# Two half-height contractions in turn: heads in 32-row blocks, queries spread into padded slots on chip

### What is the reference?

```python
x = x + tanh(g_xattn) * xattn(layernorm(x), ctx)      # below
x = x + tanh(g_ffn) * ffn(layernorm(x))               # 8 experts, top 2, 128 -> 512 -> 128

def xattn(x, cross_input, ...):                       # 16 heads of 8 columns
    q, k, v = heads(x @ Wq + bq), heads(x @ Wk + bk), heads(x @ Wv + bv)
    y = softmax(causal(q @ k.T * scale)) @ v          # 256 own keys
    qc = heads(x @ Wcq + bcq)
    kc, vc = heads(cross_input @ Wck + bck), heads(cross_input @ Wcv + bcv)
    y = y + softmax(qc @ kc.T * scale) @ vc           # 1601 context keys
    return merge(y) @ Wp + bp
```

### What was edited?

A head now takes a block of 32 rows: its 8 columns times 3 parts, in every fourth row the key rows of ones, which for two of eight such rows meet the high and low part of the shift. Heads 0 and 1 lie in rows 0 to 63, heads 2 and 3 in rows 64 to 127. Units and scores contract only the 64 rows of their head's half, and are issued with halves alternating (heads 0, 2, then 1, 3). The queries are no longer stored to DRAM: three DMAs per group spread their parts over the rows of one tile, and GpSimd (for the first group's cross queries VectorE) multiplies it with a mask of one column per head into the four slots. The turned shift is a 128 by 128 tile, stored to eight rows. The raw expert weights share the tile of the context.

```diff
-HEAD_ROWS = 3 * D
-SHIFT = GROUP * HEAD_ROWS
+HEAD_ROWS = 4 * D
+SHIFT, SHIFT_STEP = 3, 16
+HALF = P // 2
+HEAD_AT = (0, 2, 1, 3)
...
-    UNITS = [("cross", qt, i, kc) for i in range(GROUP) for qt in range(2) for kc in range(QUARTERS)]
+    UNITS = [("cross", qt, i, kc) for pair in (HEAD_AT[0:2], HEAD_AT[2:4]) for qt in range(2) for kc in range(QUARTERS) for i in pair]
...
+    def half_of(i):
+        return slice(i // 2 * HALF, (i // 2 + 1) * HALF)
...
+            def load_query_rows(n, kinds, done):
 
                 b, g = divmod(n, GROUPS)
...
+                rows = slice(g * GROUP * D, (g + 1) * GROUP * D)
+                for a, part in enumerate(QUERY_PARTS):
+                    sp.dma_start(q_rows[a:P:4, kinds, :].bitcast(F32), q_parts[rows, b, part, kinds, :].bitcast(F32)).then_inc(done, DMA)
...
-                dst = q[n % QSLOTS][SHIFT:SHIFT + 2, :, :, :].bitcast(F32).rearrange("p i s n -> p (i s n)")
...
+                dst = q[n % QSLOTS][SHIFT:P:SHIFT_STEP, :, :, :].bitcast(F32).rearrange("p i s n -> p (i s n)")
+                sp.dma_start(dst, shift_t[:, :].bitcast(F32)).then_inc(shift_in, DMA)
...
+                out = [score_banks[score_bank(GROUP * s + k)] for k in (first, first + 1)]
+                q_k = [q[n % QSLOTS][half_of(i), i, :, :] for i in pair]
+                k_k = [kx[half_of(i), g, :] for i in pair]
                 if d < STEPS - 2:
                     for c in range(PAIR):
                         k0 = T + (PAIR * d + c) * P
-                        mm = pe.matmul(out[:, c * T:(c + 1) * T], kx[:, g, k0:k0 + P], q_i[:, CROSS, :], start=True, stop=True)
+                        for j in range(2):
+                            mm = pe.matmul(out[j][:, c * T:(c + 1) * T], k_k[j][:, k0:k0 + P], q_k[j][:, CROSS, :], start=True, stop=True)
+                            if c == PAIR - 1:
+                                mm.then_inc(scores_ready, 1)
...
-                rows = slice(0, P if n == 0 else SHIFT)
                 out, q_n = ps_a[:, number % BANKS, :], q[n % QSLOTS]
                 if kind == "cross":
                     width, k0 = (QW, T + kc * QW) if kc < QUARTERS - 1 else (LAST_W, KEYS - LAST_W)
-                    mm = pe.matmul(out[:, 0:width], q_n[rows, i, CROSS, qt * P:(qt + 1) * P], kx[rows, g, k0:k0 + width],
+                    mm = pe.matmul(out[:, 0:width], q_n[half_of(i), i, CROSS, qt * P:(qt + 1) * P], kx[half_of(i), g, k0:k0 + width],
                                    start=True, stop=True)
...
             for k in range(GROUP):
-                scores(0, k)
                 unit(1, EARLY - GROUP + k)
+                if k % 2 == 1:
+                    scores(0, k - 1)
...
-                    if s + 1 < ALL:
-                        scores(s + 1, k)
+                    if s + 1 < ALL and k % 2 == 1:
+                        scores(s + 1, k - 1)
...
+            for i in HEAD_AT:
+                nc.vector.tensor_scalar(q[0][:, i, CROSS, :], q_rows[:, CROSS, :].bitcast(F32), head_mask[:, i:i + 1], None,
+                                        ALU.mult).then_inc(first_spread, 1)
...
+            def spread_queries(n):
...
+                if n >= QSLOTS:
+                    pool.wait_ge(scores_ready, GROUP * STEPS * (n - QSLOTS + 1))
+                kinds = slice(SELF if n == 0 else CROSS, SELF + 1)
+                for i in range(GROUP):
+                    a = nc.gpsimd.tensor_scalar(q[n % QSLOTS][:, i, kinds, :], q_rows[:, kinds, :].bitcast(F32),
+                                                head_mask[:, i:i + 1], None, ALU.mult)
+                a.then_inc(spread_done, 1)
...
+            spread_queries(1)
+            spread_queries(2)
             split_weights(0)
             for n in range(NG):
                 mask_probs(n)
+                if n + QSLOTS < NG:
+                    spread_queries(n + QSLOTS)
```

More of the change, by code:

```diff
@@ L45, in join_stats, with layer @@
     nc.vector.tensor_tensor(var_eps, joined[:, :, 3], joined[:, :, 4], ALU.add).then_inc(eps_done, 1)
-def layer(nc, x, ctx_t, w, q_rows, k_rows, gate_rows, out):
+def layer(nc, x, ctx_t, w, k_rows, gate_rows, out):
     B = x.shape[0]
@@ L108, in parts_no @@
         return b * M + m if e == 1 else B * M + (e - HALVED) * M + m
-    UNITS = [("cross", qt, i, kc) for i in range(GROUP) for qt in range(2) for kc in range(QUARTERS)]
+    UNITS = [("cross", qt, i, kc) for pair in (HEAD_AT[0:2], HEAD_AT[2:4]) for qt in range(2) for kc in range(QUARTERS) for i in pair]
     UNITS += [("self", qt, i, 0) for qt in range(2) for i in (0, 2)]
     NU = len(UNITS)
-    HEAD_UNITS = 2 * QUARTERS
+    FIRST_UNIT_OF = {UNITS.index(("cross", 0, i, 0)): k for k, i in enumerate(HEAD_AT)}
+    def half_of(i):
+        return slice(i // 2 * HALF, (i // 2 + 1) * HALF)
     UNITS_AHEAD = [5, 3, 4, 5, 4, 5, 5, 5]
@@ L184, in layer @@
         neg_max = sb("neg_max", [P, GROUP, 2, 2])
-        shift = sb("shift", [P, 2, GROUP * 4], F32R)
-        shift_t = sb("shift_t", [2 * GROUP * 4, P], F32R)
+        shift = sb("shift", [P, GROUP * 36], F32R)
+        shift_t = sb("shift_t", [P, P], F32R)
+        q_rows, head_mask = sb("q_rows", [P, 2, T], F32R), sb("head_mask", [P, GROUP])
         probs = sb("probs", [P, 2, GROUP, PAIR * T])
@@ L190, in layer @@
         y_tok, y_t = sb("y_tok", [P, B, 2, C]), sb("y_t", [P, T])
-        w_raw = sb("w_raw", [P, w["ffn_w"].shape[2]])
+        w_raw = ctx_in[:, 0:w["ffn_w"].shape[2]]
         ps_s = psum("ps_s", [P, BANKS, 512])
@@ L249, in layer @@
         idents_zero, idents_set, mask_set = sem("idents_zero"), sem("idents_set"), sem("mask_set")
-        half_set, q_zeroed, ones_set, pads_set, v_ones_set = (
-            sem("half_set"), sem("q_zeroed"), sem("ones_set"), sem("pads_set"), sem("v_ones_set"))
+        half_set, head_mask_set, ones_set, pads_set, v_ones_set = (
+            sem("half_set"), sem("head_mask_set"), sem("ones_set"), sem("pads_set"), sem("v_ones_set"))
         y_zeroed, rows_zeroed = sem("y_zeroed"), sem("rows_zeroed")
@@ L260, in layer @@
         kx_in = [sem(f"kx{g}_in") for g in range(GROUPS)]
-        q_in = [sem(f"q_slot{n}_in") for n in range(QSLOTS)]
+        q_rows_zeroed, shift_zeroed = sem("q_rows_zeroed"), sem("shift_zeroed")
+        cross_rows_in, own_rows_in, rows_in = sem("cross_rows_in"), sem("own_rows_in"), sem("rows_in")
+        first_spread, spread_done = sem("first_spread"), sem("spread_done")
         later_hi, later_lo, later_k_stored = sem("later_hi"), sem("later_lo"), sem("later_k_stored")
-        cross_q_stored, own_q_stored, later_q_stored = sem("cross_q_stored"), sem("own_q_stored"), sem("later_q_stored")
-        first_q_in, first_own_in = [sem(f"first_q{i}_in") for i in range(GROUP)], sem("first_own_in")
+        first_own_in = sem("first_own_in")
         unit_ready, unit_reduced = sem("unit_ready"), sem("unit_reduced")
@@ L321, in load_later_keys @@
                 for a, part in enumerate(KEY_PARTS):
-                    sp.dma_start(kx[a:SHIFT:3, g, 0:KEYS].bitcast(F32), k_rows[rows, part, :]).then_inc(kx_in[g], DMA)
+                    sp.dma_start(kx[a:P:4, g, 0:KEYS].bitcast(F32), k_rows[rows, part, :]).then_inc(kx_in[g], DMA)
             def load_keys(g, cols, done):
@@ L329, in load_keys @@
                         sp.wait_ge(ck_lo, NCK)
[L330 to L338, removed]
@@ L340, in load_head_queries @@
-            def load_head_queries(n, i, kinds, done):
+                    if a == 0:
+                        sp.wait_ge(ones_set, g + 1)
+                    sp.dma_start(kx[a:P:4, g, cols].bitcast(F32), k_parts[rows, part, cols]).then_inc(done, DMA)
+            def load_query_rows(n, kinds, done):
                 b, g = divmod(n, GROUPS)
[L343 to L346, removed]
+                rows = slice(g * GROUP * D, (g + 1) * GROUP * D)
+                for a, part in enumerate(QUERY_PARTS):
+                    sp.dma_start(q_rows[a:P:4, kinds, :].bitcast(F32), q_parts[rows, b, part, kinds, :].bitcast(F32)).then_inc(done, DMA)
@@ L348, in load_queries @@
             def load_queries(n):
[L350 to L359, removed]
+                sp.wait_ge(spread_done, n)
@@ L361, in store_shift @@
+                if n == 1:
+                    sp.wait_ge(first_spread, GROUP)
+                if n == GROUPS:
+                    sp.wait_ge(later_lo, 1)
+                load_query_rows(n, slice(0, 2), rows_in)
             def store_shift(n):
                 sp.wait_ge(shift_t_done, n + 1)
-                dst = q[n % QSLOTS][SHIFT:SHIFT + 2, :, :, :].bitcast(F32).rearrange("p i s n -> p (i s n)")
+                dst = q[n % QSLOTS][SHIFT:P:SHIFT_STEP, :, :, :].bitcast(F32).rearrange("p i s n -> p (i s n)")
@@ L365, in store_shift @@
                 sp.dma_start(dst, shift_t[:, :].bitcast(F32)).then_inc(shift_in, DMA)
             def load_weights(e):
-                if e >= 1:
+                if e == 0:
+                    sp.wait_ge(ck_ps, B * NCK)
```

(91 more changed lines are left out.)

### What did one profiled run look like?

One profiled execution on the slowest core, in us unless ns is written; L12 is line 12 of the kernel. 1 busy time (PEld: TensorE's weight loads), 2 busy tenths in 40 slices (PEclk: granted clock), 3 DMA queues, 4 the chain that ended last, 5 costly groups with the idle time before them and its releaser, 6 DMA issues.

```text
span 300.4 us, 5797 instructions; the slowest of 8 cores (295.1 to 300.4 us)
## 1 busy us (share of the span) xinstructions
PE 281.6 (94%) x2246; PEld 209.4 (70%) x2246; DVE 210.2 (70%) x468; ACT 190.4 (63%) x390; POOL 76.8 (26%) x96
## 2 busy tenths in 40 slices
PE   8977979999999999999999999999899889979994
PEld 3564858677776777767777767777566689858882
DVE  5455897888888888887888988888110264738875
ACT  1532425656765866766776676677598837986880
POOL 5496400201401221040040240240140160004421
PEclk9995995999999999999999999999999968999998
DMA  5175878203201500600600510200220000062001
GB/s 126 43 172 157 189 140 174 81 1 122 85 0 44 154 2 2 193 3 0 195 1 2 144 53 2 72 2 1 74 70 2 0 2 0 5 166 115 0 2 35
DMA packets 9138, 19.76 MB, mean 66 GB/s; under 512 B 1803, under 2 KB 4588, under 8 KB 9110
## 3 DMA queue, kind: packets, MB, share of 16 engines
q1 hardware_dynamic: 9110, 19.39, 24.7%
HBM read 12.62 MB, written 3.75 MB: 55 GB/s over the span
## 4 chain that ended last, share of the span: by engine, by line
PE 75%; DVE 9%; DMA 7%; ACT 4%; SPq 2%; issue 1%; POOL 0%; DVEq 0%; ACTq 0%; POOLq 0%
PE ps_a L505 18%; PE ps_y L540 16%; PE ps_s L470 12%; DVE max_x L977 4%; PE ps_m L470 3%; PE ps_a L628 2%; PE ps_a L629 2%; PE ps_a L632 2%; PE ps_m L695 2%; ACT probs L814 2%; DMA q<-gate_rows 2%; PE ps_s L661 2%; PE ps_a L513 2%; PE ps_s L658 2%; PE ps_s L659 2%; DMA q_rows<-q_parts 2%
## 5 line engine op out<-in xcount | busy, mean ns | idle before, releaser
L977 DVE TENSOR_REDUCE max_x<-ps_a 128x1 f32<-128x400 f32 (+1 forms) x256 | 129.2, 566 | 29.6 <-PE ps_a L505 29.1
L814 ACT ACTIVATE probs<-ps_s 128x512 f32<-128x512 f32 (+1 forms) x209 | 105.4, 564 | 58.2 <-PE ps_s L470 41.6
L505 PE MATMUL ps_a<-kx,q 96*128 96x400 f32 (+3 forms) x256 | 99.6, 404 | 4.3 <-DMA q<-q_rows 2.2
L505 PEld LDWEIGHTS ps_a<-kx,q 96*128 96x128 f32 (+1 forms) x256 | 50.4, 198 | 31.0 <-DVE max_x L977 19.0
L470 PE MATMUL ps_s<-q,kx 128*128 128x256 f32 x310 | 63.4, 292 | 1.4 <-DMA q<-shift_t 1.4
L470 PEld LDWEIGHTS ps_s<-q,kx 128*128 128x128 f32 x310 | 55.8, 195 | 4.4 <-issue 2.2
L540 PE MATMUL ps_y<-probs,v 128*9 128x256 f32 (+1 forms) x832 | 55.4, 380 | 1.2 <-POOL probs L1267 0.8
L1267 POOL TENSOR_SCALAR_AFFINE_SELECT probs<-probs 128x512 f32<-128x512 f32 x16 | 10.2, 636 | 102.9 <-ACT probs L814 102.7
L540 PEld LDWEIGHTS ps_y<-probs,v 128*9 128x9 f32 (+1 forms) x832 | 17.3, 89 | 20.7 <-ACT probs L814 3.8
L1044 DVE TENSOR_TENSOR kx<-probs,q 128x512 fp32r<-128x512 f32 (+1 forms) x20 | 14.0, 710 | 11.3 <-ACT q L893 11.1
L814 ACT ACTIVATE probs<-ps_m 128x512 f32<-128x512 f32 (+1 forms) x37 | 20.7, 560 | 0.2 <-PE ps_m L470 0.2
(11 more groups left out here) (169 smaller groups left out, 414.1 us busy)
## 6 DMA issues: line engine op xcount, KB each, us to landing
w_raw<-in_ffn_w SPq DMA_DIRECT2D x8, 512.0 KB, 4.0
kx<-k_rows SPq DMA_DIRECT2D x12, 232.1 KB, 3.7
kx<-k_parts SPq DMA_DIRECT2D x9, 232.1 KB, 4.1
k_rows<-probs SPq DMA_DIRECT2D x3, 512.0 KB, 7.9
q<-q_rows SPq DMA_DIRECT2D x28, 48.0 KB
q<-gate_rows SPq DMA_DIRECT2D x2, 512.0 KB, 6.7
probs<-gate_rows SPq DMA_DIRECT2D x2, 512.0 KB, 8.4
ctx_in<-in_ctx_t SPq DMA_DIRECT2D x2, 406.5 KB
```

The costliest lines, as they stand in the source:

```text
L505: mm = pe.matmul(out[:, 0:width], q_n[rows, i, CROSS, qt * P:(qt + 1) * P], kx[rows, g, k0:k0 + width], start=True, stop=True)
L814: act.activation(probs[:, s % 2, i, 0:n], score_banks[score_bank(number)][:, 0:n], ACT.Exp, scale=SCALE).then_inc(exp_done, 1)
L977: nc.vector.tensor_reduce(out, src, AX_X, ALU.max).then_inc(unit_reduced, 1)
```

### How fast was the old version?

| | before |
|---|---|
| median of 3 runs | 302.5 us (302.27 to 302.63) |
| profiled execution | 302.12 us, span of its slowest core 300.4 us |
| TensorE busy | 281.6 us (94%) |
| VectorE, ScalarE, GpSimd busy | 210.2, 190.4, 76.8 us |
| unit matmuls, line 505 | 256, 99.6 us |
| score matmuls, line 470 | 310, 63.4 us |
| probability matmuls, line 540 | 832, 55.4 us |
| maxima of the units, line 977 | 256, 129.2 us |
| exponentials, line 814 | 209 and 37, 105.4 and 20.7 us |

### Faster or slower?

The kernel now needs 6.9% more time.

The kernel after takes 323.35 us (322.87 to 323.58) against 302.56 us beside it: a ratio of 1.0687, with a 95% interval of 1.0669 to 1.0706. It is slower, by 20.8 us. The profiled execution took 323.25 us; the span of its slowest core is 321.5 us. Some executions of a kernel take over 1.5% longer than its fastest, with a lower granted clock on some cores; the intervals leave them out, the medians further down do not.

A forecast was written before the change was run, and what follows sets the result against it. The prediction took TensorE to bound the long middle, VectorE close behind and setting the pace after the change. From 302.5 it took 15 (middle), 3 (last stage) and 3 (start): 281.5, stated as 282 us, range 273 to 292.

The forecast's parts named there:

- If two such neighbours run at once, 2.07 us becomes about 1.04: Middle steps: five units and eight score matmuls overlap on array halves, cutting TensorE from 3.05 to 2.0 us a step.
- VectorE sets the pace: five maxima take 2.49 us: Middle steps: with TensorE at 2.0 us, VectorE paces at 2.6 us a step, saving at best about 21 us.
- The expected 15 us of the middle: Saving counted where units are made, below the best 21 us because TensorE's in-order queue serves three banks in turns.
- At the start I count 3 us: Start: one load and four multiplications replace the queries' store and reload (4.72 and 4.01 us); 3 us of it counted.
- the 36 maxima behind them stay: Start: the 36 maxima behind the queries' store and reload remain, so only 3 us of gain was counted.
- ScalarE leaves about 3 us: Last 40 us of attention, without units: ScalarE, busy 16.98 of 20 us, limits the gain to about 3 us.
- The rival named: Halves do not overlap, the step stays 3.05 us; larger shift store, masking and later start bring 306 us; slower given 0.06.

### Why was the prediction wrong?

The prediction was 282 us, faster; the kernel takes 323.35 us.

**The main cause.** The units (the matmuls of queries with keys whose row maxima VectorE takes) and the scores contract 64 rows while other matmuls next to them on TensorE contract 128. Call the number of rows the height. With all 128 rows contracted in units and scores, and nothing else changed, the kernel took 307.11 us, so the height costs 16.2 of the 20.8 us lost. With 128 rows in the first group's 36 units only, it took 311.04 us: 12.3 us go with those units, which alternate with projections of 128 rows. There one unit with its projection takes 0.79 us instead of 0.47 at the full clock, and 1.36 us once the granted clock stands at 0.50, the lower of its two levels, which it does from 40 to 60 us on all eight cores. In the kernel before, 40 to 60 us had 0.83.

On the slowest core of the profiled execution two stretches lose the most, and the clock is at 0.50 in parts of both: the first group ends 7.9 us later, and the sixth takes 35.21 us instead of 24.11. The seventh adds 3.7 us and the second to the fifth 2.4 us; what follows attention is 4.0 us shorter.

**"If two such neighbours run at once, 2.07 us becomes about 1.04."** This is the step that failed: the units and scores of a step were to take half their time. The overlap is real: two units and four scores take 0.52 us instead of 0.84. What failed is the sum made of it. It counted streams, and put the cost between matmuls of different heights at nothing. In the masked self units, TensorE's timeline before and after shows that cost:

```profile
88.28 0.28 PE L510 MATMUL ps_a<-mask_q,ident_b 128*128 128x256 bf16 x1
88.32 0.42 PE L513 MATMUL ps_a<-kx,q 96*128 96x128 f32 x2
```

```profile
95.55 0.28 PE L508 MATMUL ps_a<-mask_q,ident_b 128*128 128x256 bf16 x1
95.76 0.33 PE L511 MATMUL ps_a<-kx,q 64*128 64x128 f32 x1
```

The product behind the mask starts 0.04 us after it when it contracts 96 rows, and 0.21 us after it when it contracts 64. That is 0.17 us for one change; the pair of a unit and a projection, with two changes, takes 0.32 us more (0.79 instead of 0.47). The step with the self units takes 4.32 us instead of 3.73 (86.77 to 90.50 before), and 3.67 with 128 rows put in. The Trainium skill, page TensorEngine Tiling (Array Packing), section Key Properties, states it: "Changing tiling mode (not just tile) drains the TensorE". The trace agrees, with 0.21 against 0.04 us. That heights would mix could have been read from the change. What it costs could not be read from the rows of the kernel before: 96 and 128 rows alternate there, at 0.04 us.

**"VectorE sets the pace: five maxima take 2.49 us."** This holds for steps of five cross units, which take 2.95 us after and 2.57 us when VectorE takes half of each maximum. It does not hold for the group: with that half left out, 24.19 us became 23.23, not the 20.8 that 2.6 us a step would give. The expected 15 us of the middle went three ways. In the five-unit steps VectorE allows only 0.1 us, since the maxima wait out the probability matmuls and then the first unit (0.45 us idle). The steps with self units lose 0.6 us to the changes of height. And the other parts of the change cost about 1 us a group by themselves: with 128 rows in units and scores a group takes 24.76 us, against 23.71 before. Some 0.6 us of that lie in the step behind the self units (3.75 us instead of 3.15), where scores issued for two heads at a time wait for ScalarE. Whether that order or the on-chip spreading of the queries costs the most was not tried.

**"At the start I count 3 us."** The term was right in itself: with 128 rows in units and scores, the on-chip spreading ends the first group at 72.2 us, 3.3 us before the 75.5 of the kernel before. But it rested on "the 36 maxima behind them stay", and that failed. Before, VectorE took twenty of these maxima without a wait, 0.49 us each. With 64 rows it waits for TensorE, 0.78 us a unit at the half clock, and the group ends at 85.0 us.

**"ScalarE leaves about 3 us" in the last stage, without units.** Nothing came of it: the last group takes 16.36 us on the slowest core, 16.37 before, and up to 19.3 us on others.

**The rival named.** The slower way was that halves do not overlap, with 306 us. They do overlap, and the time is worse than that; the forecast of that rival had the wrong mechanism too. The clock, read as 1.00 in the middle windows of before, was taken as given. The half clock came here without an idle engine in the records: TensorE counts as busy for 18.50 of 20 us where the clock is 0.50. The Trainium skill, page TensorE: Matmul & The Clock Gate, section A second HAM failure mode: psum-queue depth-cycling, describes a clock that oscillates because TensorE idles briefly and often between groups of matmuls. The trace shows a different picture: the clock stays at 0.50 through all of 40 to 60 us on all eight cores. No run here separates the gaps from the half-filled array as what lowers the clock.

**What stays open.** With 128 rows in units and scores the kernel is still 4.1 us longer than before (307.11 against 302.97 beside it), though its first group ends 3.3 us earlier. Late in attention single cores fall to the half clock. About 200 us, the four cores that fell had just waited 1.79 to 3.02 us for VectorE; of the four that did not, three had waited at most 0.68 us and one 2.01. On the slowest core VectorE was late because it had itself waited 1.74 us for a reciprocal root that GpSimd computed after spreading queries. With that root computed first the kernel still took 323.77 us. In that kernel's profiled execution no core falls for long there, but its slowest core loses more at the start, so the late stretch is neither explained nor ruled out as part of the loss. With 128 rows in units and scores, the profiled core shows 1.00 from 200 to 240 us.

### What carries over to other kernels?

Two matmuls on the two halves of the array do run at once, but count what stands next to them: a change between 64 and 128 rows costs here about 0.17 us (a start 0.21 us behind instead of 0.04), while the overlap saved 0.32 us for six matmuls. Group matmuls of one height together, or keep one height, and cost a stage by the starts of its mixed sequence, not by its streams. After a change that thins TensorE's work, look at the granted clock of every core by stage, for the slowest core sets the time, and two runs may lose it at different places.

### What was not expected of the hardware?

- TensorE can stand at the half clock while its records fill the window: 20.00 of 20 us busy at 0.50 in 200 to 220 us.
- The same program brought different clocks on the cores of one run: with the twelve value projections of the first stage issued in three blocks of four, 20 to 40 us had 1.00 on core 0 and 0.54 on core 2, and the first group ended 11.9 us apart (76.01 and 87.87 us).
- Multiplying 128x512 by a column takes GpSimd 1.55 us (6.19 us for the four heads at 185.31 us), while VectorE does four of 128x256 in 2.20 us.
